# Attention kernel: maxima a quarter unit ahead, six steps of weights summed by accumulating DMAs

### Which function is being tuned?

```python
xn = _layernorm(x)
q, k, v = to_heads(xn @ w_qkv)                 # (4, 16, 2048, 32) each
q = _spectral_filter(q, sigmoid(mask_logits))
k = _spectral_filter(k, sigmoid(mask_logits))
scores = einsum('bhqd,bhkd->bhqk', q, k) / sqrt(32)
attn = softmax(scores, axis=-1)
out = einsum('bhqk,bhkd->bhqd', attn, v)       # back to (4, 2048, 512)
x = x + out @ w_out + b_out + ffn(xn)
```

### Which lines change?

Of the 16 steps of a unit, six (0, 3, 5, 8, 10, 13) are now put into a new buffer `dma_acc` by DMAs that GpSimd issues, the first as a copy and five as accumulating ones, each issued when the one before has landed. GpSimd adds nine steps (eight instructions) and the last step is read by TensorE directly. TensorE's A blocks are gone; block C multiplies three buffers by ones (`acc`, `dma_acc` and the slot of step 15) instead of one. The groups for the maxima run eight groups, a quarter of a unit, further ahead, the sums (V) trail their step by two instead of one, and SyncE's loads, the turning of the maxima and the order are moved to fit. The bank of the denominators and the two banks of the scores stay as many as before.

```diff
     RP = 8
+    EXB = 2
     GR = HQ * QT * (CPB // 2)
     EXPS = HQ * STEPS
 
-
-    ON_PE = [5, 8, 11, 14, 15]
-    ON_POOL = [s for s in range(STEPS) if s not in ON_PE]
+    LAST = STEPS - 1
+    ON_DMA = [0, 3, 5, 8, 10, 13]
+    ON_POOL = [s for s in range(LAST) if s not in ON_DMA]
...
+    INVERT_AT = 26
+    DIVIDE_AT = 5
+    READ_SUMS_AT = 9
+    READ_DENOMINATORS_AT = 33
+    EARLY = 8
+    LATE = 2
+
+    ORDER = ("SVSSGGSVSGSSGSSGSSGVSSGSGSSGSVSSGVSSGVSGSGSCSSVSGSGVSSGGSSVSGSGSVSSGSGSVSSGSGSSGSSVS"
+             "STGSSVVSGSGSSVSSGGSSVSSGSGSSGS")
+    assert [ORDER.count(k) for k in "SGVCT"] == [EXPS, GR, STEPS, 1, 1]
+
+    FREE_GR, FREE_PV, FREE_EX = 2 * GR, STEPS, EXB
...
+        dma_acc = sb("dma_acc", [P, 2, HQ, CH], F32)
...
-        ex = [pb(f"ex{i}", [P, CH], F32) for i in range(2)]
+        ex = [pb(f"ex{i}", [P, CH], F32) for i in range(EXB)]
+        d_ps = pb("d_ps", [P, CH], F32)
         o_ps = pb("o_ps", [P, CH], F32)
-        d_ps = pb("d_ps", [P, CH], F32)
...
+                def unit(qb, c, before, more):
+
+                    v = qb * CPB + c
+                    in_quad = c + 1 < CPB
+                    if c + 2 < CPB or more:
+                        sp.wait_ge(mx_read, v * GR + (FREE_GR + GR))
+                        load_qmax(qb if c + 2 < CPB else qb + 1, (c + 2) % CPB)
+                    if c == CPB - 2 and more:
+                        sp.wait_ge(mx_read, v * GR + (FREE_GR + GR + GR // HQ))
+                        load_kmax(qb + 1, 0)
+                    if before:
+                        sp.wait_ge(o_read, v + 2)
+                    if c == 0 and before:
+                        load_kv(qb, 1)
+                    if in_quad or more:
+                        load_qexp(qb if in_quad else qb + 1, (c + 1) % CPB)
+                    if before:
+                        denominators(v - 1, (c + 1) % 2)
+                    if c == CPB - 2 and more:
+                        for h in range(1, HQ - 1):
+                            sp.wait_ge(mx_read, v * GR + (FREE_GR + GR + (h + 1) * GR // HQ))
+                            load_kmax(qb + 1, h)
+                    if not in_quad and more:
+                        sp.wait_ge(pv_done, v * STEPS + (FREE_PV + STEPS // 2))
+                        load_kv(qb + 1, 0)
+                    if in_quad or more:
+                        rows(v + 1, (c + 1) % 2)
+                    if before:
+                        store(v - 1, (c + 1) % 2)
+                    if c == CPB - 2 and more:
+                        sp.wait_ge(mx_read, v * GR + (FREE_GR + 2 * GR))
+                        load_kmax(qb + 1, HQ - 1)
...
+                def maxima(v, u, before):
+
+                    for n in range(GR):
+                        if n == INVERT_AT and before:
+                            invert(v - 2)
+                        dve.wait_ge(mx_done, v * GR + (n + 1))
+                        nc.vector.reduce_max(part[:, u, n:n + 1], mx[(u * (GR + 1) + n) % 2][:, :], AX.X).then_inc(mx_read, 1)
+                        if n == 0:
+                            halves(v - 1, 1 - u)
+                    row(v, u)
...
                 def unit(v, v2, u, before):
 
                     pool.wait_ge(d_done, v + 1)
-                    for n, s in enumerate(ON_POOL[1:]):
-                        pool.wait_ge(p_ready, v * EXPS + (FREE_EX + HQ * (s + 1)))
-                        a = probs[:, ON_POOL[0] + u * STEPS % RP, :, :] if n == 0 else acc[:, u, :, :]
-                        if n:
-                            pool.wait_ge(on_pool, v * ADDS + (ADDS + n))
-                        nc.gpsimd.tensor_tensor(acc[:, u, :, :], a, probs[:, (u * STEPS + s) % RP, :, :], ALU.add).then_inc(on_pool, 1)
-                        if n == DIVIDE_AT and before:
-                            divide(v - 1, v2 - (1 - u), 1 - u)
+                    for s in range(LAST):
+                        slot = (u * STEPS + s) % RP
+                        if s in ON_DMA:
+                            j = ON_DMA.index(s)
+                            pool.wait_ge(p_ready, v * EXPS + (FREE_EX + HQ * (s + 1)))
+                            if j or before:
+                                pool.wait_ge(dma_added, v * (16 * len(ON_DMA)) + 16 * j)
+                            pool.sem_inc(dma_begun, 1)
+                            if j == 0:
+                                pool.dma_start(dma_acc[:, u, :, :], probs[:, slot, :, :]).then_inc(dma_added, 16)
+                            else:
+                                pool.dma_start(dma_acc[:, u, :, :], probs[:, slot, :, :], accum_op=ALU.add).then_inc(dma_added, 16)
+                        elif s != ON_POOL[0]:
+                            n = ON_POOL.index(s) - 1
+                            pool.wait_ge(p_ready, v * EXPS + (FREE_EX + HQ * (s + 1)))
+                            a = probs[:, (u * STEPS + ON_POOL[0]) % RP, :, :] if n == 0 else acc[:, u, :, :]
+                            if n:
+                                pool.wait_ge(on_pool, v * ADDS + (ADDS + n))
+                            nc.gpsimd.tensor_tensor(acc[:, u, :, :], a, probs[:, slot, :, :], ALU.add).then_inc(on_pool, 1)
+                            if n == DIVIDE_AT and before:
+                                divide(v - 1, v2 - (1 - u), 1 - u)
...
-                                if at in ON_PE:
-                                    act.wait_ge(on_pe, v * len(ON_PE) + (len(ON_PE) * (1 - back) + ON_PE.index(at) + 1))
+                                if at == LAST:
+                                    act.wait_ge(d_done, v + (3 - back))
+                                elif at in ON_DMA:
+                                    if before or not back:
+                                        act.wait_ge(dma_added, v * (16 * len(ON_DMA)) + 16 * (ON_DMA.index(at) + 1 - back * len(ON_DMA)))
                                 else:
                                     act.wait_ge(on_pool, v * ADDS + (ADDS * (1 - back) + max(ON_POOL.index(at), 1)))
                             act.wait_ge(ex_done, v * EXPS + (n + 1))
-                            nc.scalar.activation(probs[:, (u * STEPS + s) % RP, h, :], ex[n % 2][:, :], ACT.Exp, scale=SCALE).then_inc(p_ready, 1)
+                            nc.scalar.activation(probs[:, (u * STEPS + s) % RP, h, :], ex[n % EXB][:, :], ACT.Exp, scale=SCALE).then_inc(p_ready, 1)
...
                 def close(v, u):
+
+                    pe.wait_ge(d_read, v + 1)
                     pe.wait_ge(on_pool, v * ADDS + 2 * ADDS)
-                    for h in range(HQ):
-                        last = nc.tensor.matmul(d_ps[h * DH:(h + 1) * DH, :], ones[:, :], acc[:, u, h, :], start=False, stop=True)
+                    pe.wait_ge(dma_added, v * (16 * len(ON_DMA)) + 16 * len(ON_DMA))
+                    pe.wait_ge(p_ready, v * EXPS + (FREE_EX + EXPS))
+                    terms = (acc[:, u, :, :], dma_acc[:, u, :, :], probs[:, (u * STEPS + LAST) % RP, :, :])
+                    for k, weights in enumerate(terms):
+                        for h in range(HQ):
+                            last = nc.tensor.matmul(d_ps[h * DH:(h + 1) * DH, :], ones[:, :], weights[:, h, :],
+                                                    start=(k == 0), stop=(k == len(terms) - 1))
                     last.then_inc(d_done, 1)
 
-                def unit(v, v2, v4, w2, w4, u, before, after):
-
-                    n_scores = n_groups = n_sums = n_adds = 0
+                def unit(v, v2, v4, x2, x4, y4, u, before, after, after2):
+
+                    n_scores = n_sums = 0
+                    n_groups = EARLY
                     for work in ORDER:
                         if work == "S":
                             s, h = divmod(n_scores, HQ)
@@ -1210,21 +1242,18 @@
                             scores(v, u, s, h)
                             n_scores += 1
                         elif work == "G":
-                            if after:
-                                max_group(v + 1, w2, w4, 1 - u, n_groups)
+                            if n_groups < GR:
+                                if after:
+                                    max_group(v + 1, x2, x4, 1 - u, n_groups)
+                            elif after2:
+                                max_group(v + 2, v2 + 1, y4, u, n_groups - GR)
                             n_groups += 1
                         elif work == "V":
-                            if n_sums:
-                                sums(v, u, n_sums - 1)
+                            if n_sums >= LATE:
+                                sums(v, u, n_sums - LATE)
                             elif before:
-                                sums(v - 1, 1 - u, STEPS - 1)
+                                sums(v - 1, 1 - u, STEPS - LATE + n_sums)
                             n_sums += 1
-                        elif work == "A":
-                            if n_adds:
-                                add_up(v, u, ON_PE[n_adds - 1])
```

(52 more changed lines are left out.)

### Where does the old version spend its time?

How to read it: one execution, slowest core, us unless ns; L and a number is a source line. 1 busy time by engine, 2 the same in 40 slices (tenths; PEclk the granted TensorE clock), 3 DMA queues, 4 the chain that set the end, 5 groups by cost and what they waited for, 6 DMA issues and landing times. The chain is left out here.

```text
span 4416.9 us, 77514 instructions
## 1 busy us (share of the span) xinstructions
PE 4154.6 (94%) x23363; PEld 1325.7 (30%) x23364; DVE 2853.2 (65%) x2936; ACT 2556.2 (58%) x4558; POOL 3092.8 (70%) x761
## 2 busy tenths in 40 slices
PE   6999994899999999999999999999999999999979
PEld 3444442222222222222222222222222222222224
DVE  4333338677777777777777777777777777777434
ACT  2222220566666666666666666666666666666621
POOL 0000002788888888888888888888888888888844
PEclk8999997899999999999999999999999999999989
DMA  3444432111111111112021111111111111111057
GB/s 113 140 142 140 140 116 71 50 51 37 51 37 51 39 48 40 56 34 63 26 67 32 55 35 52 35 52 38 52 39 48 41 49 39 48 41 52 14 189 274
DMA packets 270911, 298.05 MB, mean 67 GB/s; under 512 B 50272, under 2 KB 214624, under 8 KB 270464
## 3 DMA queue, kind: packets, MB, share of 16 engines
q1 hardware_dynamic: 256192, 259.45, 19.2%
q0 software_dynamic: 5888, 20.06, 1.5%
q10 hardware_dynamic: 8640, 16.78, 1.0%
HBM read 209.07 MB, written 102.83 MB: 71 GB/s over the span
## 5 line engine op out<-in xcount | busy, mean ns | idle before, releaser
L1044 DVE TENSOR_REDUCE part<-mx 128x1 f32<-128x1024 f32 x2016 | 2381.2, 1220 | 852.6 <-PE mx L846 833.6
L1134 ACT ACTIVATE probs<-ex 128x512 f32<-128x512 f32 x4096 | 2271.1, 596 | 1100.5 <-PE ex L1172 1071.8
L1088 POOL TENSOR_TENSOR acc<-acc,probs 128x2048 f32<-128x2048 f32 x576 | 2613.5, 4537 | 44.0 <-ACT probs L1134 3.4
L1172 PE MATMUL ex<-q_exp,k_exp 98*128 98x512 f16 x4096 | 1372.0, 385 | 82.3 <-ACT probs L1134 58.7
L846 PE MATMUL mx<-k_max,q_max 96*128 96x512 f16 x4096 | 1122.9, 380 | 8.0 <-DVE k_exp L1059 5.1
L1180 PE MATMUL o_ps<-probs,v_sb 128*32 128x512 f32 x8192 | 1091.8, 605 | 1.4 <-ACT probs L1134 1.4
L1172 PEld LDWEIGHTS ex<-q_exp,k_exp 98*128 98x128 f16 x4096 | 333.5, 96 | 1510.6 <-ACT probs L1134 1192.8
L1088 POOL TENSOR_TENSOR acc<-probs 128x2048 f32<-128x2048 f32 x64 | 290.8, 4543 | 414.7 <-ACT probs L1134 414.7
L846 PEld LDWEIGHTS mx<-k_max,q_max 96*128 96x128 f16 x4096 | 394.4, 98 | 493.7 <-DVE part L1044 52.8
L202 POOL DMA_DIRECT2D xs<-in_L_attn_x x14 | 10.5, 750 | 483.2 <-PEq L457 482.8
L467 PE MATMUL mm<-xt,qk_w 128*128 128x512 f16 x1536 | 335.4, 380 | 0.0
(11 more groups left out here) (149 smaller groups left out, 1138.8 us busy)
## 6 DMA issues: line engine op xcount, KB each, us to landing
qk_scratch<-qk_out SPq DMA_DIRECT2D x128, 256.0 KB, 2.1
q_max<-qk_scratch SPq DMA_DIRECT2D x192, 128.0 KB, 2.4
k_max<-qk_scratch SPq DMA_DIRECT2D x192, 128.0 KB, 2.5
q_exp<-qk_scratch SPq DMA_DIRECT2D x192, 128.0 KB, 2.4
k_exp<-qk_scratch SPq DMA_DIRECT2D x192, 128.0 KB, 3.0
xs<-in_L_attn_x POOLq DMA_DIRECT2D x16, 1024.0 KB, 6.5
v_scratch<-v_out SPq DMA_DIRECT2D x64, 256.0 KB, 2.4
v_sb<-v_scratch SPq DMA_DIRECT2D x64, 256.0 KB, 3.3
```

Source lines behind the costliest of these rows:

```text
L1044: nc.vector.reduce_max(part[:, u, n:n + 1], mx[(u * (GR + 1) + n) % 2][:, :], AX.X).then_inc(mx_read, 1)
L1088: nc.gpsimd.tensor_tensor(acc[:, u, :, :], a, probs[:, (u * STEPS + s) % RP, :, :], ALU.add).then_inc(on_pool, 1)
L1134: nc.scalar.activation(probs[:, (u * STEPS + s) % RP, h, :], ex[n % 2][:, :], ACT.Exp, scale=SCALE).then_inc(p_ready, 1)
L1172: nc.tensor.matmul(ex[n % 2][:, :], k_exp[:, s // TT, h, s % TT * P:(s % TT + 1) * P], q_exp[:, u, h, :], start=True, stop=True).then_inc( ...
```

### How fast was the old version?

| what | value |
|---|---|
| median of 3 runs | 4419.13 us (4419.05 to 4420.57) |
| the profiled execution | 4418.58 us, span 4416.9 us |
| TensorE busy over the span | 4154.6 us (94%) |
| GpSimd, VectorE, ScalarE busy over the span | 3092.8, 2853.2, 2556.2 us |
| TensorE busy in 2000 to 3000 us of the span | 979.27 us, granted clock 1.00 |
| GpSimd, VectorE, ScalarE busy in the same 1000 us | 868.37, 721.65, 679.37 us |
| DMA share in the same 1000 us | 0.15, at 45 GB/s |

### What did the forecast say?

It took TensorE as the bound, busy 979 of 1000 us: 4.6 us saved less 1.8 us added is 2.8 us a unit, 179 us over 64 units, giving about 4240 us; with waits 4265 us, range 4200 to 4560 us.

### What happened to the run time?

Slower: a run takes 7.8% more time than it did.

The changed kernel took 4758.78 us (4747.38 to 4787.66, 4 runs), against 4419.85 us before (4 runs). The ratio is 1.0776, with a 95% interval of 1.0727 to 1.0826. It is slower by 339 us.

The account below looks back on a forecast made before the run.

Parts of the forecast that it names:

- I add a little for waits: GpSimd's DMA chain, about 52.5 us at 7.8 us each, is close to TensorE's 50.5 us: about 4240 becomes 4265 us.
- the chain of DMAs itself: GpSimd, blocked until each DMA lands: 48 us a unit plus the division at 7 us each, about 52.5 us at 7.8 us.
- its way to a slower kernel: Accumulating DMAs of 9 us or more: GpSimd takes 57.5 us a unit, frees slots late, about 4680 us; slower 0.29.
- The duration: Each accumulating 1 MB DMA, SBUF to SBUF, estimated at 7 to 8 us, from 6.5 us for loads of that size.
- Five blocks less, two more: TensorE's attention blocks: five A blocks less save about 4.6 us, two more in C cost 1.8 us, net 2.8 us a unit.

### Why was the prediction wrong?

It foretold 4265 us, faster, with a range of 4200 to 4560 us; 4758.78 us was measured. The runs split the loss so: with the reciprocal moved to a later place the kernel took 233 us less, and with the accumulating DMAs cut to small ones as well another 155 us less, 387 us in all. The kernel with both edits, whose denominators lack terms, was 49 us faster than the one before the change, and 387 less 49 makes the 338 us.

**The main cause is VectorE standing in front of the reciprocal.** The change put it before the 27th group of maxima, where the denominators hadn't landed: in each unit VectorE waited some 3.1 us, the two banks of maxima filled, and TensorE waited some 2.5 us (153.4 us in all) and then ran at half its clock for some 3 us. With the reciprocal before the 30th group and nothing else changed, the kernel took 4526.26 us instead of 4758.78 us, which is 233 us of the loss, and TensorE's wait for VectorE fell to 0.8 us. The prediction named this nowhere. It read the diff for what each engine has to do and said "I add a little for waits", 25 us; INVERT_AT = 26 and READ_DENOMINATORS_AT = 33 stood in the diff. In ORDER TensorE writes the 27th group of maxima behind 34 banks of scores, and ScalarE reads the bank of the denominators behind 33 exponentials, so the reciprocal falls due about when its input only leaves the bank. The step that failed is this one: no new wait of any size was put on TensorE's path.

**The second cause is the DMAs' traffic, by another way than foreseen.** With the accumulating DMAs cut to 64 numbers of each partition the kernel took 127 us less, and 155 us less once the reciprocal had been moved. The prediction held the chain of DMAs itself to be the danger, with GpSimd blocked on it, and its way to a slower kernel, DMAs of 9 us or more and 4680 us, isn't what happened. The duration was right: 7 to 8 us were estimated, 7.1 us measured. But GpSimd waited for the chain only 22.9 us in 1000, and it idled far longer for want of weights. What hurt was small transfers beside the large ones. The rows of the maxima, which TensorE needs in `q_exp` before the next unit's scores, landed in 5.1 instead of 1.7 us. And at the end of the passes of ScalarE's loop ScalarE stood still, 29 times with 121.1 us, without a cause that the profile can name; with the small DMAs these waits were gone. In the kernel with the reciprocal moved there were 12 of them with 31.9 us. When ScalarE's loop was made there to go round half as often, one of 3.9 us was left, the instruction packets on record fell from 167 to 120, and the kernel took 69 us less. That ScalarE's next instructions come late, because their packet stands behind those of the accumulating DMA, is the reading that fits all of this; no record names the packet's owner or times its wait.

The Trainium skill, in "DMA: Bandwidth & Descriptors", section "SWDGE vs HWDGE vs iDMA", says that each DMA engine takes its internal queues in turn, software-made and hardware-made transfers being in different ones. The trace fits that if the turns are long here, though it times no single turn: a DMA of 4 KB from the hardware queue needed 3.4 us more. For scale, in 117 us of the changed kernel (2000 to 2117 us, two units) twelve of the summing DMAs of 1 MB, two copies among them, took 50.9% of the 16 engines' time, so I estimate one at about 117 x 0.509 / 12 = 5.0 us of each engine.

**The saving on TensorE was mis-sized.** "Five blocks less, two more" was put at 2.8 us a unit, 179 us in all. With both causes taken away, the reciprocal moved and the accumulating DMAs small, the kernel was only 49 us faster than before the change. In 2000 to 3000 us TensorE is busy for 979.27 us in 1197 exponentials before (64 make a unit: 52.4 us) and for 968.52 us in 1220 in that kernel (50.8 us): 1.6 us a unit instead of 2.8 us. Where the rest went can be read from that kernel's timeline of TensorE:

```profile
2058.66 0.81 PE L1205 MATMUL ex<-q_exp,k_exp 98*128 98x512 f16 x2
2059.30 0.60 PE L846 MATMUL mx<-k_max,q_max 96*128 96x512 f16 x2
2059.74 0.87 PE L1205 MATMUL ex<-q_exp,k_exp 98*128 98x512 f16 x2
2060.44 0.60 PE L846 MATMUL mx<-k_max,q_max 96*128 96x512 f16 x2
2060.88 0.81 PE L1205 MATMUL ex<-q_exp,k_exp 98*128 98x512 f16 x2
```

Two banks of scores and one group of maxima, four matmuls, recur every 1.1 us (2058.66, 2059.74, 2060.88). Two groups, four matmuls in a row, hold TensorE for 0.87 us in the same kernel (2055.82 to 2056.69 in its timeline). ScalarE does two exponentials in 1.09 us, and five in a row in 2.81 us from 2058.42 on, with no idle time between them; there are two banks for scores: in such stretches ScalarE sets the pace, and the matmuls' overlapping records hide it, as TensorE counts as busy throughout. The A blocks would then have been filling such time before the change. This is read from the rows; no run took it by itself. Idle time took a further part: 1.65 us a unit against 1.1 us before, so that a unit became 1.0 us shorter and not 1.6 us. Some of it is the end of ScalarE's loop, which even with small DMAs still stops TensorE for 0.41 and 1.5 us in every second unit, where the kernel before stopped for 0.65 us; its stops of 0.47 us in each unit are gone instead.

**The clock.** Each gap was followed by some 3 us at 0.50, and over 900 to 4300 us the granted clock was 1.00 before, 0.94 after the change, 0.97 with the reciprocal moved and 0.99 with the accumulating DMAs small as well. The Trainium skill, in "TensorE: Matmul & The Clock Gate", says in Part 1 that the gate passes half of the pulses once the engine has idled, and under Terms that the penalty is about the time so spent times what is missing of the rate. The trace agrees on the step: behind the idle 2.47 us it is to 0.50. The 1.7 us lost behind a gap are worked out by that product and not measured by themselves. The prediction had no such term; the waits of 2.4 us on TensorE that the moved reciprocal took away make 153 us, and 233 us came back, although a new wait for the rows of the maxima had come up.

### What carries over to other kernels?

When an engine that works in order gets a rare step (a reciprocal, a read of a bank) whose input comes by a chain of other engines and DMAs, place it by the time at which the last DMA lands, with slack; a wait there holds up everything behind it, and on TensorE a stop of 2.4 us cost 3.6 us here (233 us over 64 units). Before moving work to large DMAs, look for the small transfers on a short path, rows, broadcasts and the instructions of long loops among them, and count what they will take beside the new traffic. And work taken off the busiest engine pays in full only where that engine isn't paced by another: price a saving by the stretch in which the work stood, not by its own duration.

### What did the runs show of the hardware?

The accumulating DMAs of 1 MB from SBUF to SBUF landed in 7.2 us in the median (6.9 to 9.9 us), 7.1 us together with the plain copies among them. The copies landed in 4.8 us, and in 4.6 us in the kernel where the accumulates were small. The issue of an accumulate took GpSimd 0.90 us, and a plain copy's 0.59 us.

Between the passes of ScalarE's loop, with two units in its body, the profile of the kernel before shows no wait called issue. Beside the accumulating DMAs there were 29 in 31 passes, 2.9 to 5.6 us each and some 117 us apart, the length of a pass. In three stretches around such a wait (ending at 2065.3, 2180.9 and 2301.7 us) one packet of the instruction queue was moved each time.
